# A two-part kernel: a new order for the end of attention, earlier first loads, and an update gate turned into PSUM

## The diff under test

The last turn of ORDER is written out by hand in `last_turn`: it takes over for item 6's second layer from its third slot, and for all that is left of item 7's. Two steps of each earlier turn move by a slot or two. The stacked pieces leave in halves, the high part after its own copy, and the rows of masks are put before the wait for the pieces. First loads of x and of two weights go out on ScalarE's queue, and the mask rows are loaded first; the mask's maximum for the first item is taken from them by VectorE. One small exponential on ScalarE and two products of zeros on TensorE stand at the start. In the recurrence the two halves of the update gate are transposed into two PSUM banks in place of SBUF.

```diff
@@ -139,14 +140,46 @@
                 steps.append(("finish", (before,), o))
             extra = {0: [("proj", ("k1", 0), -1)], 2: [("proj", ("q0", 0), 1)], 3: [("proj", ("k0", 0), 1)],
                      4: [("proj", ("k1", 1), -1)], 5: [("proj", ("q0", 1), 1)], 7: [("proj", ("k0", 1), 1)],
-                     14: [("back", (1, 0), -2), ("back", (1, 1), -2)], 15: [("out", (0,), -2)], 16: [("out", (1,), -2)],
-                     17: [("values", (1, 0), -1)], 18: [("values", (1, 1), -1)],
+                     14: [("back", (1, 0), -2)], 15: [("back", (1, 1), -2)], 16: [("out", (0,), -2)], 18: [("out", (1,), -2)],
+                     17: [("values", (1, 0), -1)], 19: [("values", (1, 1), -1)],
                      21: [("values", (0, 0), 1)], 22: [("back", (0, 0), 0), ("back", (0, 1), 0)], 23: [("values", (0, 1), 1)]}
             return steps + extra.get(s, [])
 
         def at_turn(it, s):
             return [(name, a, it + o) for name, a, o in at_slot(s)]
-        ORDER = [step for it in range(-1, B + 3) for s in range(SLOTS) for step in at_turn(it, s) if there(step[2])]
+        SPLIT = KC * (NU - 1) + 2
+
+        def last_turn():
+
+            Y, Z = B - 2, B - 1
+            A1, B1 = LAST0 + 1, LAST1
+            st = lambda w, kc, n, b: [("score", (w, kc, i), b) for i in n]
+            top = lambda u, qb, b, n=range(4): [("max", (u, qb, i), b) for i in n]
+            one = lambda name, b, *a: [(name, a, b)]
+
+            def slot(w, kc, b, middle, end, past=True):
+                pw, pk = (w, kc - 1) if kc else (A1, KC - 1)
+                return st(w, kc, (0, 1), b) + (one("av", b, pw, pk) if past else []) + middle + st(w, kc, (2, 3), b) + end
+            steps = slot(A1, 2, Y, top(B1, 2, Y, (0, 1)), top(B1, 2, Y, (2, 3)) + one("back", Z, 0, 0) + one("back", Z, 0, 1))
+            steps += slot(A1, 3, Y, top(B1, 3, Y, (0, 1)), top(B1, 3, Y, (2, 3)) + one("proj", Z, "k1", 0))
+            steps += one("maxT", Y, B1) + one("av", Y, A1, KC - 1) + one("proj", Z, "k1", 1)
+            steps += slot(B1, 0, Y, [], [], past=False)
+            steps += slot(B1, 1, Y, [], one("den", Y, A1) + one("finish", Y, A1))
+            steps += slot(B1, 2, Y, [], [])
+            steps += slot(B1, 3, Y, top(A1, 0, Z, (0, 1)), top(A1, 0, Z, (2, 3)))
+            steps += one("av", Y, B1, KC - 1) + top(A1, 1, Z) + one("den", Y, B1) + one("finish", Y, B1) + top(A1, 2, Z)
+            steps += one("values", Z, 1, 0) + top(A1, 3, Z) + one("values", Z, 1, 1) + one("maxT", Z, A1)
+            steps += one("back", Y, 1, 0) + one("back", Y, 1, 1) + top(B1, 0, Z)
+            steps += slot(A1, 0, Z, top(B1, 1, Z, (0, 1)), top(B1, 1, Z, (2, 3)), past=False)
+            steps += slot(A1, 1, Z, top(B1, 2, Z, (0, 1)), top(B1, 2, Z, (2, 3)))
+            steps += slot(A1, 2, Z, top(B1, 3, Z, (0, 1)), top(B1, 3, Z, (2, 3)) + one("out", Y, 0) + one("maxT", Z, B1))
+            steps += slot(A1, 3, Z, [], one("out", Y, 1))
+            steps += slot(B1, 0, Z, [], [])
+            steps += slot(B1, 1, Z, [], one("den", Z, A1) + one("finish", Z, A1))
+            steps += slot(B1, 2, Z, [], []) + slot(B1, 3, Z, [], []) + one("av", Z, B1, KC - 1)
+            steps += one("den", Z, B1) + one("finish", Z, B1) + one("back", Z, 1, 0) + one("back", Z, 1, 1) + one("out", Z, 0) + one("out", Z, 1)
+            return steps
+        ORDER = [step for it in range(-1, B) for s in range(SLOTS if it < B - 1 else SPLIT) for step in at_turn(it, s) if there(step[2])] + last_turn()
 
 
         number = {}
@@ -213,11 +246,9 @@
 
         @block.sync
         def _(sp):
-            sp.dma_start(xin[:], x[:, :, 0, :]).then_inc(xin_in, 16)
-            sp.dma_start(w0[:, 0], wq0).then_inc(w0_in[0], 16)
-            sp.dma_start(w0[:, 1], wk0).then_inc(w0_in[1], 16)
             sp.dma_start(m8[:], mask).then_inc(masks_in, 16)
             sp.dma_start(b8[:], b0.rearrange("(a n) -> a n", a=1).to_broadcast([B, 1])).then_inc(masks_in, 16)
+            sp.dma_start(mbc[:], mask[0:1, :].to_broadcast([P, T])).then_inc(mbc_in, 16)
             sp.dma_start(w0[:, 2], wv0).then_inc(w0_in[2], 16)
 
             def load_in(b):
@@ -226,8 +257,8 @@
                 if b > 0:
                     wait(sp, v_mm, "values", (0, 1), b - 1)
                     sp.dma_start(xin[:], x[:, :, b, :]).then_inc(xin_in, 16)
-                wait(sp, lo_ev, "proj", ("q0", 1), b - 1)
-                sp.dma_start(anyc[:], d_any[b:b + 1, :].to_broadcast([P, 1])).then_inc(anyc_in, 16)
+                    wait(sp, lo_ev, "proj", ("q0", 1), b - 1)
+                    sp.dma_start(anyc[:], d_any[b:b + 1, :].to_broadcast([P, 1])).then_inc(anyc_in, 16)
             for i, d in enumerate((wq1, wo1)):
                 sp.dma_start(w1[:, i], d).then_inc(weights, 16)
             sp.dma_start(ident[:], ident_in).then_inc(weights, 16)
@@ -235,25 +266,20 @@
             sp.dma_start(d_any, any8[:]).then_inc(masks_in, 16)
             sp.dma_start(d_rows, rows8[:, 0:6].bitcast(fp32)).then_inc(masks_in, 16)
             sp.wait_ge(masks_in, 64)
-            load_in(0)
 
             def ones_rows(to, n):
                 sp.dma_start(to.bitcast(fp32), d_rows[0:1, 5:6, :].to_broadcast([2, n, T])).then_inc(const, 16)
-            for h in range(2):
-                ones_rows(K0[64 * h + MAXROWS[0]:64 * h + ROWS[0], :, :], HEADS[0] // 2)
-            ones_rows(K1[MAXROWS[1]:ROWS[1], :, :], HEADS[1])
-            sp.wait_ge(const, 48 + CONST)
 
...
             def pieces(b, s, m):
 
                 for w in units_of(int(s[1]), m):
                     if there(b - 1):
                         sp.wait_ge(stacked[w], STACK[w] * b)
-                if s == "q1":
-                    sp.wait_ge(q1_ev, 4 * b + 2 * (m + 1))
-                else:
-                    wait(sp, lo_ev, "proj", (s, m), b)
                 for j, half in enumerate((hi, lo)):
+                    if s == "q1":
+                        sp.wait_ge(q1_ev, 4 * b + 2 * m + j + 1)
+                    else:
+                        wait(sp, (hi_ev, lo_ev)[j], "proj", (s, m), b)
 
                     to = d_piece[s][j].rearrange("d (m h) t -> m d h t", m=2)[m]
                     sp.dma_start(to, half[s][:, m].bitcast(fp32)).then_inc(piece_out[s, m], 16)
...
@@ -262,14 +288,23 @@
                 L, g = UNITS[w]
                 qs, ks = (("q0", "k0"), ("q1", "k1"))[L]
                 m = half_of(w)
-                sp.wait_ge(piece_out[qs, m], 32 * (b + 1))
-                sp.wait_ge(piece_out[ks, m], 32 * (b + 1))
                 wait(sp, st_mm, "score", (w, KC - 1, 3), b - 1)
                 n = DH[L]
 
                 def put(to, src):
                     sp.dma_start(to.bitcast(fp32), src).then_inc(stacked[w], 16)
                 qd, kd = (d_piece[s].rearrange("j d h t -> (j d) h t") for s in (qs, ks))
+                if L == 0:
+                    for h in range(2):
+                        at, pair = 64 * h, slice(2 * g, 2 * g + 2)
+                        put(K0[at + 3 * n:at + 3 * n + 3, pair, :], d_rows[b, 0:3, :].rearrange("r (a t) -> r a t", a=1).to_broadcast([3, 2, T]))
+                        put(Q0[at + 3 * n:at + 3 * n + 3, pair, :], d_rows[b:b + 1, 3:4, :].to_broadcast([3, 2, T]))
+                else:
+                    of = slice(4 * g, 4 * g + 4)
+                    put(K1[3 * n:3 * n + 1, of, :], d_rows[b:b + 1, 0:1, :].to_broadcast([1, 4, T]))
+                    put(Q1[3 * n:3 * n + 1, of, :], d_rows[b:b + 1, 4:5, :].to_broadcast([1, 4, T]))
+                sp.wait_ge(piece_out[qs, m], 32 * (b + 1))
+                sp.wait_ge(piece_out[ks, m], 32 * (b + 1))
                 if L == 0:
                     for h in range(2):
                         of = slice(4 * g + h, 4 * g + h + 3, 2)
@@ -278,16 +313,11 @@
                         put(K0[at + 2 * n:at + 3 * n, pair, :], kd[0:n, of, :])
                         put(Q0[at:at + n, pair, :], qd[0:n, of, :])
                         put(Q0[at + n:at + 3 * n, pair, :], qd[:, of, :])
-                        put(K0[at + 3 * n:at + 3 * n + 3, pair, :], d_rows[b, 0:3, :].rearrange("r (a t) -> r a t", a=1).to_broadcast([3, 2, T]))
-                        put(Q0[at + 3 * n:at + 3 * n + 3, pair, :], d_rows[b:b + 1, 3:4, :].to_broadcast([3, 2, T]))
                 else:
-                    of = slice(4 * g, 4 * g + 4)
                     put(K1[0:2 * n, of, :], kd[:, of, :])
                     put(K1[2 * n:3 * n, of, :], kd[0:n, of, :])
                     put(Q1[0:n, of, :], qd[0:n, of, :])
                     put(Q1[n:3 * n, of, :], qd[:, of, :])
-                    put(K1[3 * n:3 * n + 1, of, :], d_rows[b:b + 1, 0:1, :].to_broadcast([1, 4, T]))
-                    put(Q1[3 * n:3 * n + 1, of, :], d_rows[b:b + 1, 4:5, :].to_broadcast([1, 4, T]))
 
             def layer(b, sides, m):
                 if there(b):
@@ -297,6 +327,12 @@
             def place(b, w):
                 if there(b):
                     stack(b, w)
+
```

(34 more changed lines are left out.)

## The computation

```python
def _L0_cond_ref(x, mask, Wq, Wk, Wv, b):      # 16 heads of 16
    Q, K, V = (proj(Wq), proj(Wk), proj(Wv))
    att = jnp.einsum('bhqd,bhkd->bhqk', Q, K) * (1.0 / math.sqrt(Dh)) + b[0]
    m = mask[:, None, None, :]
    att = jax.nn.softmax(att * m + (1.0 - m) * NEG_INF, axis=-1)
    return jnp.einsum('bhqk,bhkd->bhqd', att, V)   # back to [B, C, T]
def _L1_cond_ref(x, mask, Wq, Wo):             # 8 heads of 32, q is key and value too
    scores = scale * jnp.einsum('bhqd,bhkd->bhqk', qh, qh)
    attn = jax.nn.softmax((scores * cmask + (1.0 - cmask) * NEG) * rmask, axis=-1)
    return (attn @ qh) @ Wo.T
def cell(h, x):                                # 256 steps, h is [8, 512]
    gi, gh = x @ W_ih + b_ih, h @ W_hh + b_hh
    r, z = jax.nn.sigmoid(i_r + h_r), jax.nn.sigmoid(i_z + h_z)
    n = jnp.tanh(i_n + r * h_n)
    return (1.0 - z) * n + z * h
x = x + _L0_cond_ref(x, cond, ...)
x = x + _L1_cond_ref(x, cond, ...)
x = x + _L2_cond_ref(cond, x, ...)             # the GRU
x = x + _L3_cond_ref(x, 1, ..., cond, ...)     # block attention and layernorm
```

## Where the time went without the edit

| what | us |
|---|---|
| median of 3 runs | 1991.92 (1991.03 to 1993.05) |
| profiled execution, its time | 1987.19 |
| its span | 1985.4 |
| busy: TensorE, VectorE, ScalarE, GpSimd | 1830.9, 1143.2, 789.8, 392.4 |
| granted clock, 30 to 55 us | 0.50 |
| granted clock, 855 to 865 us | 0.50 |
| granted clock, 870 to 880 us | 1.00 |
| granted clock, 885 to 890 us | 0.50 |
| granted clock, 915 to 920 us | 0.50 |
| score slot of the second layer with four maxima, by starts of its products with the values (870.58 to 874.62) | 4.04 |
| the same without maxima (923.48 to 927.01) | 3.53 |
| one step of the recurrence (products start at 1403.43, 1407.17) | 3.74 |

### One profiled run, no edit

The page is one execution under the profiler, slowest core; times in us unless marked ns, Lnnn a source line. Parts: engine busy times, 40 slices in busy tenths (PEclk is TensorE's granted clock), DMA queues, the critical chain, the costliest instruction groups (busy, mean ns, idle before and its releaser), DMA issues. The chain is left out here.

```text
span 1985.4 us, 85497 instructions
## 1 busy us (share of the span) xinstructions
PE 1830.9 (92%) x37678; PEld 1268.2 (64%) x37678; DVE 1143.2 (58%) x3363; ACT 789.8 (40%) x2195; POOL 392.4 (20%) x862
## 2 busy tenths in 40 slices
PE   5999999999999999968899999999999999999983
PEld 2333444444435344444888898888988888888861
DVE  4676676666666667332455555555555555555567
ACT  0554555655555666624222222222222222222224
POOL 0121211121111212010132222211222211222113
PEclk7996999999999999978999999999999999999995
DMA  6645352526162622140200000000000000000002
GB/s 145 223 131 138 104 142 69 161 65 182 46 178 58 179 68 92 34 150 1 115 13 13 13 13 13 5 12 13 13 13 13 4 13 13 13 12 12 5 3 85
DMA packets 65521, 127.65 MB, mean 64 GB/s; under 512 B 15545, under 2 KB 22201, under 8 KB 61556
## 3 DMA queue, kind: packets, MB, share of 16 engines
q1 hardware_dynamic: 62076, 121.35, 21.3%
q0 software_dynamic: 3072, 0.82, 0.2%
HBM read 77.56 MB, written 37.85 MB: 58 GB/s over the span
## 5 line engine op out<-in xcount | busy, mean ns | idle before, releaser
L399 DVE TENSOR_REDUCE mx<-MX 128x1 f32<-128x512 f32 x768 | 483.6, 684 | 202.4 <-PE MX L520 202.2
L947 PE MATMUL gate<-whh,state 128*8 128x128 f32 x16384 | 501.3, 273 | 39.2 <-DVE state L863 23.0
L456 ACT ACTIVATE pr<-ST 128x512 f32<-128x512 f32 x768 | 408.0, 596 | 235.8 <-PE ST L540 235.6
L947 PEld LDWEIGHTS gate<-whh,state 128*8 128x8 f32 x16384 | 427.2, 91 | 100.9 <-DVE state L863 97.2
L947 PE MATMUL pg<-whh,state 128*8 128x128 f32 x8192 | 275.6, 273 | 0.6 <-issue 0.6
L840 DVE STREAM_TRANSPOSE trn<-gate 128x128 f32<-128x128 f32 x256 | 81.2, 317 | 333.9 <-PE gate L947 333.9
L520 PE MATMUL MX<-K,Q 51*128 51x512 f32 (+1 forms) x768 | 238.7, 444 | 25.3 <-DMA Q<-d_rows 22.5
L895 ACT ACTIVATE rg<-pre 128x32 f32<-128x32 f32 x256 | 58.8, 230 | 506.8 <-DVE pre L842 506.8
L540 PE MATMUL ST<-Q,K 53*128 53x512 f32 (+1 forms) x768 | 244.3, 490 | 10.9 <-ACT pr L456 8.3
L540 PEld LDWEIGHTS ST<-Q,K 53*128 53x128 f32 (+1 forms) x768 | 99.6, 190 | 220.3 <-ACT pr L456 114.9
L947 PEld LDWEIGHTS pg<-whh,state 128*8 128x8 f32 x8192 | 227.9, 90 | 1.3 <-issue 1.3
(11 more groups left out here) (185 smaller groups left out, 1885.9 us busy)
## 6 DMA issues: line engine op xcount, KB each, us to landing
d_q<-hi_q SPq DMA_DIRECT2D x32, 256.0 KB, 3.0
d_q<-lo_q SPq DMA_DIRECT2D x32, 256.0 KB, 3.3
d_k<-hi_k SPq DMA_DIRECT2D x32, 256.0 KB, 2.9
d_k<-lo_k SPq DMA_DIRECT2D x32, 256.0 KB, 2.9
K<-d_k SPq DMA_DIRECT2D x64, 128.0 KB
Q<-d_q SPq DMA_DIRECT2D x64, 128.0 KB
K<-d_k SPq DMA_DIRECT2D x16, 512.0 KB
Q<-d_q SPq DMA_DIRECT2D x16, 512.0 KB
```

The costliest lines, as they stand in the source:

```text
L399: dve.reduce_max(mx[:, u, col:col + 1], bank[:, :], AX.X).then_inc(mx_red, 1)
L456: act.activation(pr[:, kc % 2, i], ST[n % 3][:, :], ACT.Exp, scale=SCALE[UNITS[w][0]]).then_inc(exped, 1)
L947: last = pe.matmul(bank[32 * j:32 * j + B, lo:hi], held[q][:, c, :], whh[:, c, o + lo:o + hi], start=first, stop=done)
```

## Expected

It took three stretches to be bound by chains rather than one busy engine: start 7 us, end of attention 14, recurrence 6. Together 27 us less than 1991.9 gave 1965 us, with a range of 1950 to 1979.

## Measured

Faster: a run takes 1.1% less time than it did.

| what | before | after |
|---|---|---|
| median of 7 runs, us | 1990.19 (1979.14 to 1993.05) | 1968.42 (1960.68 to 1973.92) |
| span of the profiled execution, us | 1985.4 | 1963.7 |

The ratio of the two kernels is 0.9890, with a 95% interval of 0.9869 to 0.9911: 22 us less, between 18 and 26.

A forecast was written before the change was run, and what follows sets the result against it.

The forecast's parts named there:

- The end of attention: Last item's units: TensorE's stops of 12.01 and 1.76 us covered by the previous item's bare scores; 14 us less.
- that count: End of attention: slots of 3.5 us bare, 4.1 with maxima, twelve bunched maxima at 0.6 us each; 12 to 17 us less.
- The start: Start of attention: first maximum at 24 to 26 us instead of 33.03, constant rows giving some back; 7 us less.
- The recurrence: 256 steps: update gate's sigmoid reads PSUM, saving some 50 ns, half lost to VectorE's write; 25 ns per step, 6 us.
- The way to the other side: Recurrence: transposes into PSUM each over 150 ns later, 26 us in all, new order gains little; about 1996 us; slower 0.03.

## Afterwards

### Why the prediction was right in direction and size, and where its terms were off

**The main cause** of the 22 us is the written-out order at the end of attention. Before, TensorE stood for 12.0 us in front of the last item's maxima, while its projected pieces went to DRAM and came back as stacked rows, and the granted clock was 0.5 (1.2 GHz) in the first slot behind the stop (0.50 from 855 to 865 us). The new order runs item 6's last scores meanwhile, and the maxima start at 860.65 us with no wait. Put alone into the kernel before, it made the end of attention 12.1 us shorter in the trace and the time 8.6 us shorter (ratio 0.9957, 0.9938 to 0.9975). The earlier start comes second, 5 to 6 us in the traces; by the times of its parts alone (8.6 and 8.1 us) the two aren't parted.

**The stop was two costs.** The prediction named both, the wait and the half clock behind it, but gave the clock no price of its own. With TensorE kept busy during the stop, and nothing else changed (one execution), the clock stayed at 1.0 (2.4 GHz), the first slot took 4.8 us in place of 7.1 and the end of attention came 2.7 us nearer. The 12 us themselves stayed. The cover of the wait is the larger part.

**The end of attention was put at 14 us less and gave 11 to 12.** The step that failed: it counted the slots as if none had a new wait. In the changed kernel item 6's last unit stands 3.33 us for its negated maxima. They were ready at 839.57 us, but GpSimd works in the common order and first masked item 7's queries (two products of 1.27 us), so that they left only after 842.73 us; the clock then fell to 0.62 and 0.69 for ten microseconds. With these maxima taken ahead of the projection the stop vanished and the end of attention came 3.9 us nearer. That kernel gained 16.6 us on the kernel before there, against 14 forecast, so the forecast lies between the order with the stop and the order without it. Another 1.6 us between the changed kernel and that one come from a dip of its clock (0.85 and 0.81 from 795 to 805 us), in front of the new order's stop; the order alone, without that dip, gained 12.1. So the transfers of the last item were covered, and a small new wait was opened by the same move.

Two more terms of that count were off. It takes twelve maxima as bunched; the order has sixteen outside the score slots (eight ahead of item 7's value products, four among them and four behind, from 864.65 to 880.40 us). And its slot lengths are those of full clock, but the granted clock was 0.51 and 0.50 from 870 to 880 us. Item 7's sixteen value products took 3.5 us there and 1.9 us in the kernel before, at full clock, so the clock cost them some 1.6 us, an estimate from these two. The other two kernels with the new order had a half clock among the bunched maxima too (0.50 and 0.63 from 870 to 880 us, and 0.50 from 855 to 865). Whether the short waits for VectorE bring it about was not tested.

**The start was put at 7 us less and gave 5.0 in the profiled execution.** The first maximum was forecast at 24 to 26 us and came at 24.85, 8.2 us earlier than before. Of this, 2.1 us went where the second unit waits for its stacked rows (3.34 us against 1.21), behind the constant rows, as the forecast had said (the old start's wait there is none to 1.21 us in five profiles); the other 1.0 us went in the value products, which ran at half clock to their end (6.2 us to the first score, against 5.1). With the constant rows sent behind the second unit's rows it didn't wait. With the start alone in the kernel before the time fell by 8.1 us (0.9959, 0.9941 to 0.9976); some 6 us of that are the start, and 2 us a shorter stretch at half clock near 170 us, which is of another length in every profile (10 to 31 us).

**The recurrence was put at 6 us less, and the runs show about 2 by the ratio, not parted from nothing.** The mechanism was right, and the size came from rows of other instructions (a Tanh, a copy), not of the sigmoid: the sigmoid's read from PSUM takes 193 ns instead of 225, and the transposes that write PSUM take 15 or 16 ns more. The forecast took a saving of 50 ns and a loss of half of it; the trace has 32 and 15. A typical step is about 15 ns shorter, and this is clear of noise: the steps of up to 3.8 us average 3.704 to 3.712 us in three profiles with the gate in PSUM, and 3.723 to 3.732 us in five with it in SBUF. But with the gate alone in PSUM the time was 0.9989 (0.9971 to 1.0006) of that before, and the 255 steps of the whole change took 960.06 us against 960.45: the sum over an execution's steps varies by 9 us between profiles with the same recurrence (955.5 to 964.2 us with the gate in SBUF), more than the 4 us that 15 ns per step are worth. The Trainium skill says on its page "ScalarE: Activation LUTs", in the section "Step-by-step: what each stage is for", that ScalarE lies closer to PSUM and VectorE closer to SBUF; the trace agrees, 32 ns less for the one and 15 ns more for the other, though the page speaks of where ScalarE writes, and here it reads.

**A term was missing.** The spread of each item's late steps over six slots costs 1.4 us over the steady part of attention. Alone in the kernel before it lost just that (2.16 us behind at the eleventh unit, 3.57 at the forty-fifth, full clock in both).

**The sum.** 27 us were forecast and 21.8 measured by the medians. The three parts alone gave 8.6, 8.1 and 2.2 us by their ratios; with 1.4 us off for the late steps that is 17.5, against an interval of 18 to 26 for the whole. Each part has an interval of some 3.5 us to either side, so they add up within their uncertainty. The single profiled executions differ by 21.7 us, and some 3.4 us of that are stretches at a lower clock that fell differently. Near 170 us these gave 1.9 us and just behind attention 3.1; the dip at 795 to 805 us took 1.6. About 18 us are left, an estimate, close to the sum of the parts.

**The way to the other side was added up wrongly.** The forecast let slower transposes cost 26 us and the new order gain little, and came to 1996 us. But 1991.9 and 26 less 7 for the start is 2011, so 1996 holds only if the order still gains some 15 us. The transposes took 15 or 16 ns more each, not over 150, so this didn't come about.

### What to carry to other kernels

Where a last item has nothing behind it to fill its transfers, look for work of the item before that can be held back, and start the transfers in front of it. When steps are moved in an order that all engines share, look at each engine's own queue, also that of the idle one: here two products on GpSimd, busy 20% of the time, held back rows that TensorE waited for. Before a difference between two traces is put down to an edit, look whether it was already there ahead of the edited place, and whether the granted clock differed there. Compare a small gain per step with the spread of the sum over all steps, not only with the median step.

### What the runs showed of the hardware that was not expected

A stop of 12 us on TensorE cost 2.4 us more than itself, since the granted clock was 0.5 afterwards; a stop of 3.3 us was followed by 0.62 and 0.69 in the next two windows of 5 us. The clock also fell to 0.51 and 0.50 for 10 us with no wait over 0.4 us in the 10 us ahead of it, in the part with the bunched maxima. And of two engines on one tile, turning it into PSUM made ScalarE's read of 128x16 faster by 32 ns and VectorE's write of 128x64 slower by 15 ns.
